# Moving three conditioning products of a four-layer transformer stack between two stages, with new conditioning loads, a new order at the start, and a first guess of the inverse root in one operation

### What is the reference?

```python
# layer 0: attention of 16 heads, then an MLP of 2048
ada = (silu(cond_BD) @ Wada.T + bada).reshape(Bs, 1, 6, Cx)
gamma1, gamma2, scale1, scale2, shift1, shift2 = [ada[:, :, i, :] for i in range(6)]
x = x + attn(_ln(x) * (scale1 + 1.0) + shift1) * gamma1
h = gelu_tanh((_ln(x) * (scale2 + 1.0) + shift2) @ Wfc1.T + bfc1)
x = x + (h @ Wfc2.T + bfc2) * gamma2
# layer 1: attention of 16 heads with a sparse mask
proj = t_emb @ W_ada.T + b_ada
scale, shift = (proj[:, :C], proj[:, C:])
h = (x - mu) * rsqrt(var + LN_EPS)
h = h * (1.0 + scale[:, None, :]) + shift[:, None, :]
...
# layer 2: rms norms, attention of 8 heads, gated MLP
# layer 3: 8 small expert MLPs, a layer norm, an output product
```

### Which lines change?

The three modulation rows of the first MLP (`gamma2` of layer 0, scale and shift of layer 1) get their products at the end of the first attention: one before the last output product, two in place of the 13 matmuls there, with the spread of `gamma2` and its sum with the bias. Their weights are loaded during that attention into its own buffers. The ScalarE copies and the sums of the other two rows stand at the start of the MLP, between four matmuls whose results nobody reads and four more, in place of 12 such. In the conditioning stage x comes in two loads of 512 KB (tokens laid out by partition) where it came in four of 256 KB, the first modulation product goes ahead of the transposes, six matmuls end the stage in place of five and the rest of the rope tables moves from VectorE to GpSimd. The first guess of the inverse root takes one operation and one drain where it took two of each, in every norm, and the factor that ScalarE waits for comes after VectorE's first row.

```diff
@@ -95,9 +95,7 @@
-    v.tensor_scalar(it, x.bitcast(I32), 1, None, ALU.logical_shift_right)
-    v.drain()
-    v.tensor_scalar(y.bitcast(I32), it, -1.0, float(magic), ALU.mult, ALU.add)
+    v.tensor_scalar(y.bitcast(I32), x.bitcast(I32), -0.5, float(magic), ALU.mult, ALU.add)
     v.drain()
...
@@ -211,12 +209,7 @@
             root.then_inc(self.rs_done, 1)
-            v.drain()
-        else:
-            v.drain()
-            last = slice(n - 1, n)
-            v.scalar_tensor_tensor(R.rs4[:, 2, last], R.mv[:, last, 0], -1.0, R.rs4[:, 1, last], ALU.mult,
-                                   ALU.mult).then_inc(self.rs_done, 1)
+        v.drain()
         for t in range(n - 1):
...
@@ -224,6 +217,10 @@
             row.then_inc(self.xn_done, 1)
+            if t == 0 and not self.rms:
+                last = slice(n - 1, n)
+                v.scalar_tensor_tensor(R.rs4[:, 2, last], R.mv[:, last, 0], -1.0, R.rs4[:, 1, last], ALU.mult,
+                                       ALU.mult).then_inc(self.rs_done, 1)
...
@@ -232,9 +229,9 @@
-    def tensor_warm(self, pe):
-
-        for _ in range(14 if self.rms else 12):
+    def tensor_warm(self, pe, times):
+
+        for _ in range(times):
             pe.matmul(self.banks[0][:], self.R.identr[:], self.R.hTh[:, 0, :], start=True, stop=True)
...
@@ -248,7 +245,7 @@
     def tensor_all(self, pe):
-        self.tensor_warm(pe)
+        self.tensor_warm(pe, 12)
         for k in range(NK):
...
@@ -311,7 +308,7 @@
                                "mod_rows", "mod_sum"))
-        x_in = [S.sem(f"x_in{t}") for t in range(NT)]
+        x_in = [S.sem(f"x_in{i}") for i in range(2)]
         half = L2.D // 2
...
@@ -324,8 +321,8 @@
                 sp.dma_start(R.cT[:], D["condT"]).then_inc(c_in, 16)
-                for t in range(NT):
-                    sp.dma_start(R.X[:, t, :], D["x"][t * P:(t + 1) * P, :]).then_inc(x_in[t], 16)
+                for i in range(2):
+                    sp.dma_start(R.X[:, 2 * i:2 * i + 2], D["x"][:, 2 * i:2 * i + 2]).then_inc(x_in[i], 16)
                 for i, g in enumerate(GROUPS):
...
@@ -343,6 +340,9 @@
                                    base=0, pattern=[[-1, P]], channel_multiplier=1).then_inc(id_done, 1)
+                pool.wait_ge(tab_act, 2)
+                pool.tensor_copy(R.cos2[:, :, half:], R.cos2[:, :, 0:half])
+                pool.tensor_scalar_mul(R.sin2[:, :, 0:half], R.sin2[:, :, half:], -1.0)
...
@@ -377,17 +377,21 @@
                 pe.wait_ge(c32_done, 1)
-                for _ in range(14):
-                    pe.matmul(pm[1][:, 0:256], R.ident[:], R.c32[:].rearrange("p i k c -> p (i k c)"), start=True, stop=True)
+                def warm(times):
+
+                    for _ in range(times):
+                        pe.matmul(pm[1][:, 0:256], R.ident[:], R.c32[:].rearrange("p i k c -> p (i k c)"), start=True,
+                                  stop=True)
+
+                warm(14)
+                product(0)
                 for k in range(NK):
                     norm.tensor_turn(pe, k)
-                product(0)
                 product(1)
...
                 sums(1)
-                for _ in range(5):
-                    pe.matmul(pm[1][:, 0:256], R.ident[:], R.c32[:].rearrange("p i k c -> p (i k c)"), start=True, stop=True)
+                warm(6)
...
@@ -395,7 +399,7 @@
                 for t in range(NT):
-                    v.wait_ge(x_in[t], 16)
+                    v.wait_ge(x_in[t // 2], 16)
                     v.bn_stats(R.st6[:, t, :], R.X[:, t, :])
...
@@ -411,9 +415,6 @@
                     split_tile(v, R, t)
-                v.wait_ge(tab_act, 2)
-                v.tensor_copy(R.cos2[:, :, half:], R.cos2[:, :, 0:half])
-                v.tensor_scalar_mul(R.sin2[:, :, 0:half], R.sin2[:, :, half:], -1.0)
         S.close()
...
@@ -566,7 +567,7 @@
             qb = S.sb("qb", [P, C])
-            G, bG = S.sb("G", [P, C]), S.sb("bG", [P, C])
+            G, bG = S.sb("G", [P, C]), R.G1
             nrm = S.sb("nrm", [P, 4, 4 * 8])
...
@@ -584,6 +585,11 @@
             GROUPS = (NMOD, L0_SCALE2, L0_SHIFT2)
+            LATER_GROUPS = (NMOD + 1, L1_SCALE, L1_SHIFT)
+            later_wmod = [wmod[:, 0], S.room(R, "later_wmod", [P, NK, C], 48 * KB)[:],
+                          raw[:].rearrange("p t g w -> p (t g w)").rearrange("p (k c) -> p k c", k=NK)]
+            later_in = [S.sem(f"later_in{i}") for i in range(3)]
+            R.mod_ps = psA
         if not is2:
...
@@ -887,6 +893,13 @@
                     sp.dma_start(pre[0][:, 0], D["l0m_w"][0]).then_inc(pre_in, 16)
+                    sp.dma_start(later_wmod[1], D["wmod"][LATER_GROUPS[1]]).then_inc(later_in[1], 16)
+                    sp.wait_ge(mod_mm, 3)
+                    sp.dma_start(later_wmod[0], D["wmod"][LATER_GROUPS[0]]).then_inc(later_in[0], 16)
+                    sp.wait_ge(xg_done, 1)
+                    sp.dma_start(bG[:], bcast_rows(D["gam_b"][1])).then_inc(g_in, 16)
+                    sp.wait_ge(st_later, 4 * (NG - 1))
+                    sp.dma_start(later_wmod[2], D["wmod"][LATER_GROUPS[2]]).then_inc(later_in[2], 16)
                 elif is1:
...
@@ -1145,6 +1158,11 @@
+                def later_product(x, ps):
+
+                    pe.wait_ge(later_in[x], 16)
+                    modulation_products(pe, R.c32, 0 if x == 0 else LATER_GROUPS[x], later_wmod[x], ps).then_inc(mod_mm, 1)
+
...
@@ -1202,10 +1220,18 @@
                         run(job, i)
+                    if is0 and n == WEIGH_AT[-1]:
+                        later_product(0, psS[0])
                     out_parts(n)
+                    if is0 and n == FINAL_AT[-1]:
+                        pe.wait_ge(mod_rows, 4)
+                        modulation_spread(pe, R.pick, rows, psS[1]).then_inc(mod_sum, 1)
+                        for x in (1, 2):
+                            pe.wait_ge(out_read, 2 + x)
+                            later_product(x, psA[x - 1])
                     if is1 and n in TURN_AT:
                         turn_x(TURN_AT.index(n))
-                for _ in () if is1 else range(13 if is0 else 5):
+                for _ in range(5 if is2 else 0):
                     pe.matmul(psT[0][:], R.identr[:], hTh[:, 0, :], start=True, stop=True)
...
@@ -1379,6 +1405,10 @@
                         o_copy(NG - 1, LAST_NORM_AT.index(n - 1), 1)
+                    if is0 and n - 1 == LAST_NORM_AT[-1]:
+                        act.wait_ge(mod_mm, 4)
+                        act.wait_ge(mod_sum, 3)
+                        act.activation(rows[:], psS[0][:], ACT.Copy).then_inc(mod_rows, 1)
                     if n in WEIGH_AT:
...
@@ -1728,6 +1758,10 @@
                         run(job, i)
+                if is0:
+                    v.wait_ge(mod_sum, 4)
+                    v.wait_ge(g_in, 16 * 3)
+                    v.tensor_tensor(bG[:], psS[1][:], bG[:], ALU.add)
                 if is1:
...
@@ -1886,15 +1920,13 @@
         else:
-            G, bG = S.sb("G", [P, C]), S.sb("bG", [P, C])
+            G, bG = R.G1, S.sb("bG", [P, C])
             b1 = S.sb("b1", [P, HID // P])
-            wmod = S.sb("wmod", [P, 2, NK, C])
-            rows = S.sb("rows", [P, C])
-            psM = [S.ps(f"psM{i}", [P, 512]) for i in range(2)]
-            mod_mm, mod_rows, mod_sum, mod_read = (S.sem(n) for n in ("mod_mm", "mod_rows", "mod_sum", "mod_read"))
-            wmod_in = [S.sem(f"wmod_in{i}") for i in range(2)]
+            rows = S.sb("rows", [P, 2, C])
+            psM = R.mod_ps
+            mod_rows, mod_sum = (S.sem(n) for n in ("mod_rows", "mod_sum"))
             b1_in = S.sem("b1_in")
-            GROUPS = (NMOD + 1, L1_SCALE, L1_SHIFT)
+            GROUPS = (L1_SCALE, L1_SHIFT)
         psG = [S.ps(f"psG{i}", [P, 512]) for i in range(NB)]
...
@@ -1932,17 +1964,11 @@
                 if not swiglu:
-                    sp.dma_start(wmod[:, 0], D["wmod"][GROUPS[0]]).then_inc(wmod_in[0], 16)
-                    sp.dma_start(G[:], bcast_rows(D["gam_b"][1])).then_inc(small_in, 16)
                     sp.dma_start(bG[:], bcast_rows(D["gam_o"][1])).then_inc(small_in, 16)
-                    sp.dma_start(wmod[:, 1], D["wmod"][GROUPS[1]]).then_inc(wmod_in[1], 16)
                 sp.dma_start(raw[:], D["l3_w" if swiglu else "l1a_w"]).then_inc(later_in, 16)
...
                     load(blk)
-                    if not swiglu and blk == 4:
-                        sp.wait_ge(mod_mm, 1)
-                        sp.dma_start(wmod[:, 0], D["wmod"][GROUPS[2]]).then_inc(wmod_in[0], 16)
...
@@ -1980,35 +2006,23 @@
-                def modulation(n):
-                    pe.wait_ge(wmod_in[n % 2], 16 * (n // 2 + 1))
-                    if n > 0:
-                        pe.wait_ge(mod_rows, n)
-                    modulation_products(pe, R.c32, 0 if GROUPS[n] > NMOD else GROUPS[n], wmod[:, n % 2],
-                                        psM[0]).then_inc(mod_mm, 1)
-
-                def sums(n):
-                    if n > 0:
```

(50 more changed lines are left out.)

### What does the profiler show before the change?

How to read it: one execution, slowest core, us unless ns; L and a number is a source line. 1 busy time by engine, 2 the same in 40 slices (tenths; PEclk the granted TensorE clock), 3 DMA queues, 4 the chain that set the end, 5 groups by cost and what they waited for, 6 DMA issues and landing times. The chain is left out here.

```text
span 561.5 us, 10619 instructions; the slowest of 8 cores (555.8 to 561.5 us)
## 1 busy us (share of the span) xinstructions
PE 507.0 (90%) x3749; PEld 415.6 (74%) x3749; DVE 349.2 (62%) x1048; ACT 310.9 (55%) x736; POOL 137.7 (25%) x141
## 2 busy tenths in 40 slices
PE   6797999999998899999988999899868989999896
PEld 5496878667776677777867867778647869999684
DVE  3686586688665624533276765765679557686564
ACT  1455987878850624334035879996457345554341
POOL 0002583654110113711311450000043001212050
PEclk9898999999998999999999999999979999999999
DMA  8693000240000994220050053000510076460000
GB/s 202 199 235 104 1 2 2 76 151 2 1 2 11 289 346 171 75 76 0 1 187 3 2 176 145 1 2 1 178 48 2 2 269 227 180 225 1 19 2 37
DMA packets 9892, 51.29 MB, mean 91 GB/s; under 512 B 2288, under 2 KB 3184, under 8 KB 5744
## 3 DMA queue, kind: packets, MB, share of 16 engines
q1 hardware_dynamic: 9552, 50.60, 26.6%
q10 hardware_dynamic: 288, 0.02, 0.0%
HBM read 50.09 MB, written 0.52 MB: 90 GB/s over the span
## 5 line engine op out<-in xcount | busy, mean ns | idle before, releaser
L1308 ACT ACTIVATE l0a_prob<-l0a_prob,l0a_nmin 128x512 f32<-128x512 f32 x64 | 46.0, 720 | 9.5 <-DVE l0a_nmin L1516 9.5
L1516 DVE CUSTOM_DVE_ANT_0 l0a_prob<-l0a_psS,l0a_mask 128x512 f32<-128x512 f32 x64 | 42.6, 685 | 1.7 <-issue 1.7
L2061 DVE TENSOR_TENSOR res_l0m_wl<-res_l0m_stage,res_l0m_wh 128x1024 fp32r<-128x1024 f32 x14 | 18.7, 1341 | 35.6 <-ACT res_l0m_wh L2023 35.6
L1105 PE MATMUL l0a_psT<-res_ident,l0a_prob 128*128 128x128 f32 x256 | 39.3, 276 | 0.5 <-ACT l0a_PT L1317 0.5
L2121 POOL TENSOR_TENSOR l0m_hidl<-l0m_hid,l0m_hidh 128x512 fp32r<-128x512 f32 x16 | 20.8, 1300 | 71.0 <-DVE l0m_hidh L2080 71.0
L1105 PEld LDWEIGHTS l0a_psT<-res_ident,l0a_prob 128*128 128x128 f32 x256 | 30.5, 141 | 7.7 <-issue 2.4
L1317 ACT ACTIVATE l0a_PT<-l0a_psT 128x512 f32<-128x512 f32 x48 | 28.4, 591 | 12.4 <-PE l0a_psT L1105 12.1
L1964 PE MATMUL l2m_psG<-res_hTh,res_l2m_wh 128*128 128x256 f32 x124 | 34.7, 280 | 0.0
L1964 PE MATMUL l2m_psG<-res_hTh,res_l2m_wl 128*128 128x256 f32 x124 | 34.6, 279 | 0.0
L1964 PE MATMUL l2m_psG<-res_hTl,res_l2m_wh 128*128 128x256 f32 x124 | 34.6, 279 | 0.0
L2023 ACT ACTIVATE res_l0m_wh<-res_l0m_stage 128x1024 fp32r<-128x1024 f32 x14 | 14.7, 1055 | 32.2 <-PE l0m_psY L1975 27.9
(11 more groups left out here) (507 smaller groups left out, 1582.8 us busy)
## 6 DMA issues: line engine op xcount, KB each, us to landing
res_l2m_stage<-in_l2m_w SPq DMA_DIRECT2D x8, 1536.0 KB, 6.6
res_l0m_stage<-in_l0m_w SPq DMA_DIRECT2D x8, 1024.0 KB, 6.3
l1a_wmod<-in_wmod SPq DMA_DIRECT2D x4, 1024.0 KB, 6.7
l0a_wmod<-in_wmod SPq DMA_DIRECT2D x3, 1024.0 KB, 5.8
l0m_wmod<-in_wmod SPq DMA_DIRECT2D x3, 1024.0 KB, 11.8
res_l_raw<-in_l_w SPq DMA_DIRECT2D x1, 3072.0 KB, 16.6
res_l_raw<-in_l1a_w SPq DMA_DIRECT2D x1, 2432.0 KB, 22.2
res_l_raw<-in_l2a_w SPq DMA_DIRECT2D x1, 2304.0 KB, 13.0
```

The source lines that it names most:

```text
L1105: mm = pe.transpose(psT[m % 2][:, c * P:(c + 1) * P], prob[:, m % NP, k0:k0 + P], R.ident[:])
L1308: act.activation(p, p, ACT.Exp, bias=nmin[:, n % NP:n % NP + 1], scale=-1.0, accum_out=ssum[:, n:n + 1]).then_inc(exp_done, 1)
L1516: v.tensor_tensor_reduce(prob[:, n % NP, 0:W], psS[n % NS][:, 0:W], other, -L.scale, BIG, ALU.add, ALU.min, nmin[:, n % NP:n % NP + 1]).th ...
L2061: v.tensor_tensor(wl[:, blk % 2, i, :], stage[:, blk % 2, i, :], f32(wh[:, blk % 2, i, :]), ALU.subtract).then_inc(w_lo, 1)
```

### How fast was the old version?

| | before |
|---|---|
| time, median of 3 runs | 564.6 us (564.13 to 564.94) |
| profiled execution, time | 563.55 us |
| its span, slowest core (core 5) | 561.5 us |
| spans of the eight cores | 555.8 to 561.5 us |
| granted TensorE clock, mean of each core | 0.982 to 0.990 |
| TensorE matmul (PE) busy | 507.0 us, 90% |
| TensorE weight load (PEld) busy | 415.6 us, 74% |
| VectorE (DVE) busy | 349.2 us, 62% |
| ScalarE (ACT) busy | 310.9 us, 55% |
| GpSimd (POOL) busy | 137.7 us, 25% |
| DMA packets moved | 51.29 MB, 91 GB/s mean |

### What happened to the run time?

Run time went down by 1.2%.

| | before | after |
|---|---|---|
| time, median of 4 runs | 564.77 us (564.13 to 566.61) | 557.83 us (556.30 to 559.92) |
| ratio | | 0.9882 (95% interval 0.9859 to 0.9904) |
| profiled execution, time | 563.55 us | 559.92 us |
| spans of the eight cores | 555.8 to 561.5 us | 549.5 to 558.1 us |
| median of those spans | 559.8 us | 553.1 us |

The change makes the kernel 6.9 us faster (564.77 - 557.83), between 5.4 and 8.0 us by the interval. The forecast was 9.4 us, with a range that holds the result.

What follows compares the result with a forecast made beforehand. TensorE was taken to set the first MLP's time. Gains of 6.1 + 1.0 + 0 + 1.1 + 1.5 = 9.7 us, rounded for a little lost, gave 555.2 us, range 552.2 to 559.5 us.

Steps and rivals of the forecast that it cites:

- The MLP loses 6.1 us: First MLP: products (3.2 us), sums (1.9 us) and spread (1.0 us) leave TensorE's queue, 6.1 us less.
- The end of the first attention gives 1 us: End of first attention: one product fills TensorE's 1.62 us wait, the rest takes 3.1 us instead of 4.17; about 1 us gained.
- The start of the MLP neither gains nor loses: Start of first MLP: two sums (1.9 us) replace four idle matmuls beside statistics and root; no gain or loss.
- The conditioning stage gains 1.1 us through the product moved ahead, and 0.5 us through the factor and the tables: Conditioning stage: a product fills TensorE's 1.83 us wait, worth about 1.1 us; moved factor and tables give about 0.5 us.
- The shorter root gives 1 us over four norms: Four norms beyond the conditioning one: one operation and its drain less, about 0.25 us each, 1 us together.

### Why was the prediction right, and where it was 2.6 us off?

The kernel went from 564.77 to 557.83 us, 6.9 us less, where 9.4 us less were forecast. The main cause is that the three conditioning products, their spread and their two sums left TensorE's queue in the first MLP, a stage in which TensorE never waits: from its first to its last gelu the MLP went from 80.4 to 74.2 us, 6.2 us less. With the same amount of TensorE work put back there on data already in SBUF, without any weight load, the stretch was 80.4 us again and the kernel took 1.0021 (0.9988 to 1.0053) of the time before. So neither the 3 MB of loads that left the stage nor ScalarE's copies gave those 6.2 us.

Step by step:

- **The MLP loses 6.1 us.** Right: 3.2 us of products, 1.9 us of sums and 1.0 us of spread were read from the groups by line, each with 0.0 us of idle time before it; 6.2 us were measured.
- **The end of the first attention gives 1 us.** Near in size, and not for the reason given: on six of the eight cores, the slowest among them, the stretch from the last output product to the statistics of the MLP went from 6.2 to 5.42 us, on the other two from 4.66 to 5.42 us. Two things were not seen. The six cores had run this stretch at half the granted clock (0.50 from 174 to 176 us on the slowest, behind a wait of 1.62 us), the other two at 1.00 behind the same wait; with a product in that wait all eight had 1.00. So the new end is longer than the old one at the same clock, and what it gained is the clock. And TensorE no longer sets the end of the stage: VectorE's new addition ends 0.86 us behind it (179.78 against 178.92 us). Across the whole attention only 0.5 us are left of it as a median (147.45 to 146.95 us, first bias addition to the first scaled row of the MLP), and the shorter root has 0.3 us in that. A part went elsewhere: on four of the eight cores the granted clock was at 0.50 for a while between 123 and 145 us, and from the first exponential to the last output product they took 119.8 to 120.5 us, the other four 118.9 to 119.0, and all eight cores of the kernel before 119.4 to 119.6. Such a fall came and went between traces of kernels with the same attention (no core in one of them), and its cause stays open.
- **The start of the MLP neither gains nor loses.** Right by the median of the profiled execution, 8.4 against 8.35 us, and that was luck: with the two sums between the first matmuls of the stage, 33 of 48 cores in six traces took 8.9 to 10.7 us for it, and the median core 9.0 to 10.2 us in four of them. The engine times were summed and the clock was not. Around the sixteen matmuls of one column the granted clock fell to 0.50 on such cores, and on one the transposes took 3.62 us instead of 2.20. With twelve wide matmuls in front instead, all 16 cores in two traces took 8.3 to 8.4 us. Moving the two sums back inside the MLP for that gave no time: it cost about 1.8 us there, and the kernel took 0.9894 of the time before, where the changed kernel took 0.9882 and 0.9901 in other series.
- **The conditioning stage gains 1.1 us through the product moved ahead, and 0.5 us through the factor and the tables.** This step failed. With the old loads, order and tables put back into the changed kernel the first exponential of the attention started at 51.15 us, with the new start at 51.3 us in the same series. The forecast put a product into TensorE's wait and counted its time as gained; TensorE's part did get shorter (the last matmul of the products started at 17.1 us instead of 18.7), but the row of a product is copied by ScalarE, and ScalarE's program has two sines ahead of the copies, which wait for VectorE's angles. On one core the first product was done at 13.31 us and its row was copied at 18.56. With the copies ahead of the sines, and nothing else altered, the first sum started at 17.45 instead of 19.0 us and the first exponential at 48.95 instead of 51.3 us. The loads took a part too: with x in two loads of 512 KB two tiles instead of one are left to be read behind the last landing, and the last statistics start 0.63 us behind it instead of 0.02 us; the last landing itself was not earlier. The factor behind the first row was worth 0.08 us, which the forecast had inside its 0.5 us; together with the shorter root it took 0.3 us off the chain to the first row (3.47 to 3.13 us), which the two loads took back.
- **The shorter root gives 1 us over four norms.** Right in sum by chance. One operation and its drain are the 0.25 us that were forecast, and so the chain from the statistics to the first row of the first MLP went from 2.72 to 2.40 us, the factor included. But the chains of the second attention and of the gated MLP went from 3.0 to 2.39 and from 3.10 to 2.50 us, as an idle time of about 0.4 us inside each, for which the profile shows no wait, went too (0.3 us of each difference); why is not shown. Both were back at 3.0 and 3.10 us with the long root. The last stage did not get shorter, 35.2 us against 35.0.

The measured 557.83 us are 2.6 us above the forecast of 555.2 us. The conditioning stage was forecast 1.6 us shorter; the first exponential came at 52.3 us in the kernel before and, in four traces of kernels with the new start and ScalarE's old order, at 52.9, 51.3, 51.9 and 51.45 us, so this stage holds between 0.6 and 2.2 us of the miss. What remains can lie in the clock at the start of the MLP and inside the first attention. On the slowest core of the profiled execution the first exponential came at 54.9 us, after a wait of 1.54 us for the query bias; its attention was one of the four with the clock at 0.50 for a while, and the start of its MLP took 9.1 us. How much of the miss each of these holds was not separated.

The Trainium skill, page "TensorE: Matmul & The Clock Gate", in the section "Part 1: The HAM clock gate", says that the full clock is not the default state but is released by activity of the array and taken back when it is quiet. The traces agree in part: the clock was 0.50 behind the wait at the end of the attention on six cores and 1.00 on all eight with a product in that wait, but two cores kept 1.00 behind the same wait.

### What carries over to other kernels?

Work that leaves the queue of an engine without idle time was worth its busy time here (6.1 us read, 6.2 us measured), and what it costs elsewhere depends on whether the wait that it fills is followed by another engine's work in program order: before moving a product forward, follow its result to the engine that reads it, and look at what stands ahead of that read. Where filler matmuls are replaced by other work, look at the granted clock on all cores behind the place, and in more than one trace: here it fell on 33 of 48 cores with one-column matmuls between the fillers and on none of 16 with wide ones alone, and the slowest core sets the time. A stage that ends in a common barrier is released by whichever engine ends last, so a small addition on a side engine can take back what the main engine saved. Before loads are merged, look at the work that could run on the first pieces: here one tile more was left to be read behind the last landing, which cost 0.6 us.

### What did the runs show of the hardware?

- The granted clock at one place of the program is not the same on the eight cores: in the kernel before, the end of the first attention ran at 0.50 on six cores and at 1.00 on two (6.2 and 4.66 us for the same instructions), all eight behind the same wait of 1.62 us.
- Sixteen matmuls of 128x1 between wide ones kept TensorE busy by the profile (1.84 to 2.20 us), and yet the clock fell to 0.50 while they ran on one core and stayed at 1.00 on another.
- A 256 KB load of one row broadcast to all partitions, issued at the start of a stage just ahead of a mask of 1 MB, landed 5.8 us after its issue on one core and 7.5 us on another (27.06 to 34.57 us), 4.0 to 7.8 us over all traces, and VectorE waited up to 1.86 us for it on some cores.
- Fewer and larger loads of x brought no earlier start, although fewer packets were moved in all (9604 against 9892): the last load landed at 9.3 to 10.1 us with two loads and at 9.5 to 10.0 us with four, as medians of the cores.
- In two of the norms the chain of small VectorE operations had one idle time of 0.37 to 0.43 us for which the profile shows no wait, on all eight cores; with one operation less in the program it was gone.
